# Graph layer with attention and experts on one core: edge records sorted in groups of 32 that are carried from chunk to chunk

**Trace summary.** One profiled execution on the slowest core, in us unless ns is written; L12 is line 12 of the kernel. 1 busy time (PEld: TensorE's weight loads), 2 busy tenths in 40 slices (PEclk: granted clock), 3 DMA queues, 4 the chain that ended last, 5 costly groups with the idle time before them and its releaser, 6 DMA issues.

```text
span 1252.4 us, 20254 instructions
## 1 busy us (share of the span) xinstructions
PE 1031.2 (82%) x5500; PEld 833.9 (67%) x5501; DVE 748.6 (60%) x1665; ACT 591.5 (47%) x1534; POOL 689.3 (55%) x658
## 2 busy tenths in 40 slices
PE   2399959996677787877887666399999999999996
PEld 1267735563566666656665335389999999999995
DVE  9998846664587877777777688633333333333330
ACT  0154425557776776776766553133333333333331
POOL 4648757777777777777777760223333333333332
PEclk9699969997788988888887878599999999999998
DMA  7012123333333333333333459812222222222221
GB/s 166 0 42 82 37 54 106 105 105 104 103 103 101 106 101 102 104 103 102 101 106 103 133 173 375 270 28 35 34 34 34 34 35 37 36 38 34 34 35 17
DMA packets 57517, 108.12 MB, mean 86 GB/s; under 512 B 16718, under 2 KB 39155, under 8 KB 55395
## 3 DMA queue, kind: packets, MB, share of 16 engines
q0 software_dynamic: 33792, 73.32, 23.4%
q1 hardware_dynamic: 23260, 33.36, 8.5%
q10 hardware_dynamic: 390, 0.60, 0.2%
HBM read 88.83 MB, written 18.40 MB: 86 GB/s over the span
## 4 chain that ended last, share of the span: by engine, by line
PE 59%; DVE 16%; issue 11%; POOL 6%; DMA 3%; DVEq 2%; ACT 2%; ACTq 0%; POOLq 0%
PE ps L743 16%; PE ps L754 16%; PE ps L613 11%; POOL rec_d L500 6%; PE ps L622 5%; PE ps L660 5%; DVE arena_c L1195 5%; DMA arena_c<-y_d,arena_e 2%; PE ps L576 1%; PE ps L733 1%; PE ps L645 1%; PE ps L752 1%; DVEq L1183 1%; DVE arena_c L1245 1%; ACT arena_e L835 1%
## 5 line engine op out<-in xcount | busy, mean ns | idle before, releaser
L510 POOL DMA_INDIRECT arena_c<-y_d,arena_e x440 | 431.3, 980 | 145.0 <-issue 87.1
L613 PE MATMUL ps<-arena_c,arena_e 128*125 128x256 f32 x880 | 271.3, 436 | 113.4 <-DVE arena_c L1195 85.9
L613 PEld LDWEIGHTS ps<-arena_c,arena_e 128*125 128x125 f32 x880 | 170.2, 210 | 192.7 <-issue 135.7
L1195 DVE TENSOR_TENSOR arena_c<-arena_c,ps 125x256 f32 x440 | 183.1, 416 | 105.5 <-PE ps L613 89.3
L536 POOL DMA_INDIRECT out<-arena_a,bn x56 | 92.8, 1657 | 278.0 <-ACT arena_a L970 275.0
L835 ACT ACTIVATE arena_e<-arena_e 128x125 f32<-128x125 bf16 x440 | 201.5, 508 | 83.1 <-PE ps L613 65.3
L959 ACT ACTIVATE arena_d<-ps,small 128x128 f32<-128x128 f32 x448 | 121.6, 382 | 184.3 <-PE ps L743 184.3
L754 PE MATMUL ps<-arena_c,arena_d 128*128 x896 | 208.4, 386 | 0.0
L754 PEld LDWEIGHTS ps<-arena_c,arena_d 128*128 128x128 f32 x896 | 165.6, 190 | 27.0
L1474 DVE TENSOR_SCALAR arena_a<-ps,small 128x128 f32<-128x128 f32 x112 | 40.8, 406 | 171.0 <-PE ps L733 171.0
L743 PEld LDWEIGHTS ps<-arena_a,arena_d 128*128 128x128 f32 x896 | 106.0, 194 | 2.6 <-DVE arena_a L1474 1.2
(11 more groups left out here) (318 smaller groups left out, 1319.8 us busy)
## 6 DMA issues: line engine op xcount, KB each, us to landing
arena_c<-in_W SPq DMA_DIRECT2D x8, 1024.0 KB, 8.1
arena_a<-in_W SPq DMA_DIRECT2D x8, 1024.0 KB, 12.5
arena_c<-y_d,arena_e POOLq DMA_INDIRECT x440, 2.8
x<-in_x SPq DMA_DIRECT2D x5, 560.0 KB
z_d<-x SPq DMA_DIRECT2D x5, 560.0 KB
out<-x SPq DMA_DIRECT2D x5, 560.0 KB
y_d<-arena_c SPq DMA_DIRECT2D x15, 125.0 KB
y_d<-arena_a SPq DMA_DIRECT2D x10, 125.0 KB
```

Source lines behind the costliest of these rows:

```text
L510: pool.indirect_dma_start(ring[:, b % GR, :], None, io["y_d"], bass.IndirectOffsetOnAxis(gix[:, b:b + 1], 0)).then_inc(gth[b % GR], 16)
L613: nc.tensor.matmul(pair(b), sel[b % SR], ring[:, b % GR, :], start=True, stop=True).then_inc(g_mm, 1)
L1195: V.tensor_tensor(part, part, pair(b), ALU.add).then_inc(g_acc, 1)
```

**Old kernel.**

| what | value |
|---|---|
| time, median of three | 1253.79 us |
| profiled execution: its own time, its span | 1254.2 us, 1252.4 us |
| TensorE, VectorE, ScalarE, GpSimd busy | 1031.2, 748.6, 591.5, 689.3 us |
| scatters of records (L500) | 60, 72.8 us |
| gathers of y (L510) | 440, 431.3 us |
| chain that ended last: scatters L500 | 6% of the span |
| weight loads of the sort's matmuls (L591) | 400, 147 ns each |

**Task.**

```python
# x: (3125, 256); src, dst: (50000,), both indices of nodes; edge_weight: (50000,)
xn = layernorm(x)
gathered = edge_weight[:, None] * xn[dst]
support  = segment_sum(gathered, src, num_segments=3125)
h        = relu(concat([xn, support], axis=1) @ W + b)
x = x + h + mix(xn)                 # projection, batch norm, linear attention
x = x + experts(layernorm(x))       # top 2 of 8 experts, hidden size 1024
```

**Change tried.** A group holds 32 records instead of 8. A group that a chunk leaves unfinished is not written out: a small matmul picks the last group of each tile out of the staged chunk, ScalarE copies it, and another matmul adds it to the first group of the same tile in the next chunk. So one chunk has at most 128 groups and one scatter (20 in all, instead of 60), and 415 blocks hold all edges instead of 440. The one-hot of the place in a group has 32 columns instead of 24. The one-hots are laid out with two edge columns side by side (the groups' one-hot with four) and the fields are multiplied in one at a time. The layer norm's small steps now stand before the group arithmetic on VectorE, 10 tiles of y instead of 6 go before the first chunk, three of them before the slots are summed, and the records are read back in two halves on two queues.

```diff
-GE = 8
-GCOL = 3
-NQ = GCOL * GE
+GE = 32
+NQ = GE
-KG = (KC * T + NT * (GE - 1)) // GE
+KG = (KC * T + 2 * NT * (GE - 1)) // GE
-EB = (NK * KG + NT * (EG - 1)) // EG
-BQ = 112
+EB = (EC * T + NT * 127) // 128
+BQ = 104
-AHEAD = 6
+AHEAD = 10
+EARLY = 3
...
+            for k in range(1, NK):
+                P.tensor_scalar(place_hot[:, k, :], iota[0:NT, :], gfirst_t[:, k:k + 1], None, ALU.is_equal).then_inc(e_place, 1)
...
                 pool.wait_ge(e_stage, k + 1)
-                for g in range(GCOL):
-                    m = 128 if g + 1 < GCOL else KL
-                    pool.indirect_dma_start(io["rec_d"], bass.IndirectOffsetOnAxis(didx[0:m, GCOL * k + g:GCOL * k + g + 1], 0),
-                                            stage[0:m, k, g, :], None).then_inc(e_scat, 16)
+                pool.indirect_dma_start(io["rec_d"], bass.IndirectOffsetOnAxis(didx[:, k:k + 1], 0), stage[:, k, :], None).then_inc(e_scat, 16)
...
+            for t in range(EARLY):
+                tile(t)
+            for u in range(5):
+                pe.wait_ge(e_prod, u + 1)
...
+            for t in range(EARLY, AHEAD):
                 tile(t)
             for k in range(NK):
                 pe.wait_ge(e_hot, k + 1)
                 need(pe, e_stage, k - 1)
                 for c in range(KC):
-                    mm = nc.tensor.matmul(ps[:, k % 2, 0:NF * NQ], hotp[k % 2][:, :, c], hotf[k % 2][:, c // 4, :, c % 4],
-                                          start=(c == 0), stop=(c == KC - 1))
+                    mm = nc.tensor.matmul(ps[:, k % 2, 0:NF * NQ], hotp[k % 2][:, c // 4, :, c % 4], hotf[k % 2][:, c // 2, :, c % 2],
+                                          start=(c == 0), stop=(k == 0 and c == KC - 1))
+                    if k >= 1 and c == KC // 2:
...
+                        pe.wait_ge(e_stage, k)
+                        nc.tensor.matmul(ps[0:NT, 3, 0:NF * NQ], keep_on[:, k - 1, :], stage[:, k - 1, :], start=True, stop=True).then_inc(e_left, 1)
+                if k >= 1:
+                    pe.wait_ge(e_place, k)
+                    pe.wait_ge(e_carry, k)
+                    mm = nc.tensor.matmul(ps[:, k % 2, 0:NF * NQ], place_hot[:, k, :],
+                                          carry[(k - 1) % 2], start=False, stop=True)
                 mm.then_inc(e_mm, 1)
                 if AHEAD + k < NT:
                     tile(AHEAD + k)
...
+            def carry_out(k):
+                act.wait_ge(e_left, k + 1)
+                nc.scalar.activation(carry[k % 2].rearrange("p (f e) -> p f e", f=NF),
+                                     ps[0:NT, 3, 0:NF * NQ].rearrange("p (e f) -> p f e", f=NF), ACT.Copy).then_inc(e_carry, 1)
+
             for k in range(NK):
                 stage_out(k)
                 if AHEAD + k < NT:
                     tile(AHEAD + k)
+                if k + 1 < NK:
+                    carry_out(k)
+
+            act.wait_ge(e_scat, 16 * NK)
+            act.dma_start(recs_raw.rearrange("p q e f -> p q (e f)")[:, 2:4, :],
+                          io["rec_d"][0:SPARE, :].rearrange("(q p g) n -> p q (g n)", q=4, p=BQ)[:, 2:4, :]).then_inc(recs_in, 16)
...
                 need(v, e_mm, k - 1)
-                V.tensor_tensor(hotp[h], e_p[:, cols].unsqueeze(1).to_broadcast([T, 128, KC]), iota_c, ALU.is_equal)
-                q4 = e_q[:, cols].rearrange("p (a c) -> p a c", c=4)
-                chain(V.tensor_tensor(hotq[h], q4.unsqueeze(2).to_broadcast([T, KC // 4, NQ, 4]),
-                                      iota_c[:, 0:NQ, :].rearrange("p q (a c) -> p a q c", c=4), ALU.is_equal))
-                for a in range(KC // 4):
-                    part = slice(KC * k + 4 * a, KC * k + 4 * a + 4)
-                    last = V.tensor_tensor(hotf[h][:, a, :, :].rearrange("p (f q) c -> p f q c", f=NF),
-                                           hotq[h][:, a, :, :].unsqueeze(1).to_broadcast([T, NF, NQ, 4]),
-                                           field[:, :, part].unsqueeze(2).to_broadcast([T, NF, NQ, 4]), ALU.mult)
+                V.tensor_tensor(hotp[h], e_p[:, cols].rearrange("p (a c) -> p a c", c=4).unsqueeze(2).to_broadcast([T, KC // 4, 128, 4]),
+                                iota_c.unsqueeze(1).to_broadcast([T, KC // 4, 128, 4]), ALU.is_equal)
+                two = [T, KC // 2, NQ, 2]
+                chain(V.tensor_tensor(hotq[h], e_q[:, cols].rearrange("p (a c) -> p a c", c=2).unsqueeze(2).to_broadcast(two),
+                                      iota_c[:, 0:NQ, 0:2].unsqueeze(1).to_broadcast(two), ALU.is_equal))
+                for f in range(NF):
+                    last = V.tensor_tensor(hotf[h][:, :, NQ * f:NQ * f + NQ, :], hotq[h],
+                                           field[:, f, cols].rearrange("p (a c) -> p a c", c=2).unsqueeze(2).to_broadcast(two), ALU.mult)
                 last.then_inc(e_hot, 1)
-                if k == 0:
+                if k == 1:
...
-            V.tensor_tensor(ACC, ACC, bg[0:T, :].unsqueeze(1).to_broadcast([T, NT, C]), ALU.add).then_inc(acc_init, 1)
+            bias(0, HB)
...
+            V.tensor_tensor(gix4, high4, psb[:, 1, :, :], ALU.add).then_inc(gix_ready, 1)
+            v.wait_ge(e_tr, 2)
             V.tensor_copy(row4, psb[:, 2, :, :])
             chain(V.tensor_copy(w4, psb[:, 3, :, :]))
-            V.tensor_tensor(gix4, high4, psb[:, 1, :, :], ALU.add).then_inc(gix_ready, 1)
```

More of the change, by code:

```diff
@@ L35 @@
 NK = EC // KC
-GE = 8
-GCOL = 3
-NQ = GCOL * GE
+GE = 32
+NQ = GE
 NF = 6
 EG = 128 // GE
-KG = (KC * T + NT * (GE - 1)) // GE
-assert NK * KC == EC and KG <= GCOL * 128
-EB = (NK * KG + NT * (EG - 1)) // EG
-BQ = 112
+KG = (KC * T + 2 * NT * (GE - 1)) // GE
+assert NK * KC == EC and KG <= 128
+EB = (EC * T + NT * 127) // 128
+BQ = 104
 assert EB <= 4 * BQ
@@ L184, in build @@
         cut = cutter(A)
-        hotq = [cut(NQ * KC // 2, BF16)[0:T, :].rearrange("p (a q c) -> p a q c", q=NQ, c=4) for _ in range(2)]
-        hotf = [cut(NF * NQ * KC // 2, BF16)[0:T, :].rearrange("p (a n c) -> p a n c", n=NF * NQ, c=4) for _ in range(2)]
+        hotq = [cut(NQ * KC // 2, BF16)[0:T, :].rearrange("p (a q c) -> p a q c", q=NQ, c=2) for _ in range(2)]
+        hotf = [cut(NF * NQ * KC // 2, BF16)[0:T, :].rearrange("p (a n c) -> p a n c", n=NF * NQ, c=2) for _ in range(2)]
         cut = cutter(A[:, 15000:])
@@ L191, in build @@
         cut = cutter(A[:, 15000:])
-        hotp = [cut(64 * KC, BF16)[0:T, :].rearrange("p (n c) -> p n c", c=KC) for _ in range(2)]
+        hotp = [cut(64 * KC, BF16)[0:T, :].rearrange("p (a n c) -> p a n c", n=128, c=4) for _ in range(2)]
         hb = [cut(C)[0:T, :] for _ in range(2)]
@@ L197, in build @@
         field = cut(NF * EC // 2, BF16)[0:T, :].rearrange("p (f c) -> p f c", f=NF)
-        iota_c = cut(128 * KC // 2, BF16)[0:T, :].rearrange("p (n c) -> p n c", c=KC)
-        staged = cut(NK * GCOL * GE * NF // 2)
+        iota_c = cut(128 * 4 // 2, BF16)[0:T, :].rearrange("p (n c) -> p n c", c=4)
+        staged = cut(NK * GE * NF // 2)
         ebase = staged[0:T, 0:NT * NK // 2].bitcast(F16)
-        stage = staged.bitcast(BF16).rearrange("p (k g n) -> p k g n", k=NK, g=GCOL)
-        didx = cut(NK * GCOL, I32)
-        tile_row = cut(BQ, I32)
+        stage = staged.bitcast(BF16).rearrange("p (k n) -> p k n", k=NK)
+        didx = cut(NK, I32)
+        keep_on = cut((NK - 1) * NT // 2 + 1, BF16)[:, 0:(NK - 1) * NT].rearrange("p (k t) -> p k t", t=NT)
+        carry = [cut(GE * NF // 2, BF16)[0:NT, :] for _ in range(2)]
+        gfirst_t = cut(NK)[0:NT, :]
+        tile_row = ED[:, 4096 - BQ:4096].bitcast(I32)
+        place_hot = A[0:NT, 10000:10000 + NK * 64].bitcast(BF16).rearrange("p (k n) -> p k n", k=NK)
         cut = cutter(ED)
@@ L221, in build @@
         etile_i = cut(1, I32)[0:BQ, :]
-        assert 4 * 64 + EC // 2 + 2 * EC + NK * GCOL * NT + 4 * NT + 6 <= GR * C
+        in_tile, in_chunk = [cut(NT * NK) for _ in range(2)]
+        assert 2 * EC + 3 * NK * NT + 4 * NT + 6 <= 2700
         cut = cutter(R[:, GR * C - 256:])
@@ L232, in build @@
         tot_b = cut(NT * NK // 2, BF16)[0:T, :]
-        lval = cut(GCOL)
-        dest, over_, spare, keep = [cut(NK * GCOL).rearrange("p (k g) -> p k g", k=NK) for _ in range(4)]
-        ktot = cut(NK)
+        dest, over_, spare, keep = [cut(NK) for _ in range(4)]
+        dumped = cut(NK)
         gtile, nblk, bcum = [cut(NT) for _ in range(3)]
@@ L321, in build @@
         e_tile, e_mem, e_pairs, e_field = sem("edge_tiles"), sem("edge_members"), sem("edge_pairs"), sem("edge_fields")
+        e_part, e_read, e_place = sem("edge_partial_groups"), sem("edge_places_read"), sem("edge_first_places")
+        e_left, e_carry = sem("edge_groups_left"), sem("edge_groups_carried")
         e_bits, e_offs = sem("edge_bits"), sem("edge_offsets")
@@ L390, in _ @@
                     sp.dma_start(bres, io["b_res"].partition_broadcast(T)).then_inc(ld_w, 16)
-            sp.wait_ge(e_scat, 16 * NK * GCOL)
```

(129 more changed lines are left out.)

15 lines of the change are left out of this document (8 added, 7 removed).

**Predicted.** The prediction took GpSimd to bound the sort and the kernel after it. From 1253.8 us it took 31 for gathers and 3 for reading back, added 4 for carry and TensorE: 1224 us, between 1209 and 1242.

**After the run.** The edit saved 2.1% of the run time.

The changed kernel took 1226.01 us (median of 8 runs) beside 1252.64 us for the kernel before: ratio 0.9789, 95% interval 0.9778 to 0.9800, 26.6 us less, just over 2 per cent.

A forecast was written before the change was run, and what follows sets the result against it.

The forecast's parts named there:

- The sort is bound by GpSimd: Old sort: GpSimd's 60 scatters, 1.5 us each, 4.5 us a chunk, set its pace from 78.1 to 168.0 us.
- Twenty chunks take the 90 us that the scatters took, so the sort ends where it ends now: New sort: VectorE becomes the limit at 4.5 us a chunk, 90 us for twenty, so its end hardly moves.
- The price of an instruction on VectorE: Sort's one-hots: 0.55 ns an element plus 0.07 us an instruction, so 0.43 us for each of seven instructions of 640 elements.
- 4 us of loss for the carry and for TensorE's wider matmuls: New sort: the carry's chain fits into a chunk, but TensorE is close and its matmuls get a third more columns; 4 us added.
- 3 us from reading back in halves with the gather indices taken out first: After the sort: reading the records in two halves, gather indices taken out first, should give back 3 us.
- 25 x 1.25 = 31 us, all on the path; VectorE doesn't become the limit: Gather stage: 25 gathers fewer at GpSimd's 1.25 us each save 31 us; VectorE would have about 50 us work in 60.
- The way to be slower: New sort: groups of two halve VectorE's rate on seven 640-element instructions, 50 us more, 1274 us, still within 2%.

**Why the prediction came out near, and which of its steps failed.**

The forecast was 1224 us, the measured time 1226.0. The agreement is luck: two wrong terms had opposite signs. The forecast took 31 us for the gathers and nothing for the sort, and the traces have 17.8 and 10.6. Its 4 us of loss for the carry did not come, and 4.2 us that it had not foreseen were lost behind the last gather.

- **The main cause of the measured 26.6 us.** The larger part is the 25 gathers fewer (415 blocks of edges instead of 440): they shorten the gather stage by 17.8 us (564.0 to 546.2). With 440 blocks put back into the changed kernel it took 1245.2 us, so the blocks alone are worth about 18 us and the rest about 8.5. The rest is the sort: its last scatter starts 10.6 us earlier (157.4 instead of 168.0 us), and the first gather 13.3 us earlier, since both of the old sort's limits, TensorE and GpSimd, went at once. Behind the last gather 4.2 us are given back.
- **"The sort is bound by GpSimd", failed.** With one scatter a chunk, which leaves two thirds of the groups unwritten, the old kernel took 1252.0 us, ratio 0.9989: nothing to speak of. TensorE was just as full (4.64 us a chunk, of which 2.87 us for the sort's 20 matmuls). With the new layout of the one-hots alone the old kernel took 1257.9 us, because then the 60 scatters were the limit. With both it took 1232.2 us. A chain of waits that names one engine had hidden another of the same height. The prediction saw TensorE busy 86.42 of 92 us, but took it for a risk of the new sort rather than a limit of the old one.
- **"Twenty chunks take the 90 us that the scatters took, so the sort ends where it ends now", failed in its second half.** VectorE does set the pace, and the size was near: 16 of its chunks take 4.34 us each, and with the first four, which are longer and have other arithmetic between them, all twenty take 95.5 us (57.9 to 153.4) instead of 90. But they start at 57.9 us, 20 us ahead of the first old scatter at 78.1 us; the two stretches were compared by length and not laid on one time axis. VectorE's first comparison itself starts 4.9 us earlier than the old one (62.8 us), after the reordering of the steps ahead of it; how much of the sort's 10.6 us that gave is not shown, as no run had the reordering alone. The price of an instruction on VectorE (an element 0.55 ns, an instruction 0.07 us more) held: 0.43 us were forecast for 640 elements, and six such instructions took 2.50 us.
- **4 us of loss for the carry and for TensorE's wider matmuls, failed.** VectorE never waits for TensorE in the new sort, so nothing was lost there. A third more columns did not slow the matmuls: 20 of them fell from 2.87 us to 2.13, through the new layout of what TensorE reads. With 144 columns and the layout alone it is 1.53 us. The weights' columns used to lie 40 bytes apart and now lie 8 apart, the moving ones 8 and now 4. The Trainium skill, "SBUF — State Buffer", section "Door 1: The DMA port swizzle", says that SBUF is read in lines of 16 bytes and wants at least two hits in a line. The trace agrees for the weights (40 bytes is one hit a line, 8 bytes two): a weight load fell from 147 to 114 ns. No run here moved one operand alone.
- **3 us from reading back in halves with the gather indices taken out first, held.** From the landing of the last scatter, when the reading back starts, to the first gather it was 181.0 - 170.0 = 11.0 us and is 167.7 - 159.6 = 8.1 us. The reading itself gave little of it (5.28 and 5.00 us in the chain of work that ended last); the rest lies in the steps between it and the first gather.
- **"25 x 1.25 = 31 us, all on the path; VectorE doesn't become the limit", failed.** GpSimd's side of it held: 25 gathers at its mean pace of 1.285 us are 32 us, and with the attention's reciprocal replaced by a copy the stage took 534.3 us, 29.7 less than before. But in the changed kernel 14.6 us came back as waits for places in the ring of 15 buffers that the gathers write. Busy time of 50 in 60 us said that VectorE had room on average. It says nothing of a single reciprocal of 3.35 us that nothing can overtake. The four places in PSUM that TensorE fills and VectorE empties are full, TensorE stands for 3.3 us, and the matmuls behind it, 0.38 us each at 2.4 GHz, take 0.63 us at 1.2 GHz: their median was 0.63 us, and 0.38 us with the reciprocal in two halves. GpSimd then waits for the ring, and a segment of the attention (from one of its 25 reciprocals to the next) takes 13.8 us where GpSimd needs about 12.9. In the old kernel the same stall was there (TensorE waited 74.4 us for VectorE's additions in the attention part, 72.4 us in the new one and 41.2 us there with the reciprocal in two halves), but a segment with 10.9 gathers took GpSimd 14.0 us, and the ring hid it. Doing the reciprocal in two halves with two additions between them, all work kept, took 1210.7 us, ratio 0.9642: 15 us below the changed kernel, about what the fewer gathers had failed to bring, and GpSimd's waits for the ring were gone (a segment of 12.85 us).
- **The way to be slower, that the layout with two edge columns side by side halves VectorE's rate,** did not come: 640 elements took 0.48 us from start to end, 576 had taken 0.45.

How much of the 15 us is the wait itself and how much the clock stays open: no run parts them. The low clock doesn't follow from the whole reciprocal alone: in the changed kernel with 440 blocks, where each reciprocal was whole as well, the median of the same matmuls was 0.38 us and the attention part's clock 0.89. Nor is the 4.2 us behind the last gather explained beyond what the timeline shows, VectorE's additions there alternating with the node steps.

**What to carry to other kernels.**

Before a cut is credited to one engine, look in a timeline of one period for a second engine without a gap; two limits of one height have to go together, and removing either alone measures as nothing or as a loss. Lay the new limit's start on the time axis, not only its length. When the engine that sets a stage's pace gets less to do, ask for the longest single instruction of its neighbours and whether the buffers in between cover it: a long instruction cut in two, with other work between, can be worth about as much as the work that was saved (here 15 and 18 us). The cut was measured on the changed kernel only; in the kernel before, where GpSimd never waited for the ring, it was not tried.

**What the runs showed of the hardware that was not expected.**

- The sort's matmuls of 144 columns took 2.87 us for 20 with weights 40 bytes apart, and 1.53 us with weights 8 bytes and moving columns 4 bytes apart; weight loads fell from 147 to 114 ns. With 192 columns it is 2.13 us.
- An indirect scatter of 128 rows took 0.97 us alone and about 1.8 us when it began beside VectorE's comparison of 2560 elements (1.79 us at 104.87, comparison from 104.39). All 17 scatters of the old kernel that began inside a comparison took 1.78 to 2.20 us, and all others 0.90 to 1.32. Its median was 0.97 us in the old kernel and 1.08 us with the layout alone, where VectorE had no gaps, and so 60 of them took 96.5 us instead of 89.9. The Trainium skill, "GPSIMD Engine Reference", section "1. Specifications", says that GpSimd shares its interfaces to SBUF with VectorE, with contention when a VectorE instruction has two inputs in SBUF, among others. The comparison is such an instruction, and these traces agree.
- Gathers of 128 rows of 1 KB came every 1.25 us at best, 0.95 busy and 0.30 between two, in each kernel.
- In the changed kernel TensorE was busy 0.46 of the 4 us from 500 to 504 us, and the granted clock was 0.50 (1.2 GHz) from 504.9 to 508.6 us; one segment on, after a wait of 2.47 us, the same eight matmuls met 1.00 and took 1.89 us instead of 3.62. The two reciprocals of 256 elements took 1.75 us each where one of 512 took 3.35 us, so cutting it cost 0.15 us a tile.
